# A three-layer transformer block on 8 cores: projections and attention scores from split fp32r to plain float32, four heads in row tiles of 32 rows

### What is the reference?

```python
# x (32,256,256), cond_1024 (32,256), ctx_1024 (32,77,256); 16 heads of 16, d_ff 1024, all float32
xn = _adaln(x, noise_emb, ln1_w, ln1_b)           # layer norm, gain and offset from cond @ w.T
q, k, v = jnp.split(xn @ qkv_w.T, 3, axis=-1)
q = _rope(q.reshape(B, L, N_HEADS, HEAD_DIM)); k = _rope(k.reshape(B, L, N_HEADS, HEAD_DIM))
x = x + _attn(q, k, v) @ sa_out_w.T               # softmax(q k / 4) v, 256 x 256 for each head
xn = _adaln(x, noise_emb, ln2_w, ln2_b)
q = _rope((xn @ q_w.T).reshape(...)); k = _rope((context @ k_w.T).reshape(...)); v = (context @ v_w.T).reshape(...)
x = x + _attn(q, k, v) @ ca_out_w.T               # 256 x 77 for each head
xn = _adaln(x, noise_emb, ln3_w, ln3_b)
x = x + (gelu(xn @ ffn_w1.T + ffn_b1) @ ffn_w2.T + ffn_b2)
```

### What was edited?

Projections, context projections and output projections are plain float32 products, and their weights are used as loaded; only the feed forward keeps split fp32r. The stacks of queries and keys hold plain float32, 16 rows for the dimensions of a head in tiles of 32 rows, four heads side by side, with the row of the maxima (and of ones) as the last row of each tile. Queries and keys of one sequence are scattered by 4 transfers (2 in cross attention) in place of 12 (6), and no stack rows are cleared. Stacks and rotated queries and keys alternate between two buffers. The maxima are turned and sent into the stack in two halves of eight heads. The rotation has one addition in place of a subtraction and an addition. Banks, slots of the probabilities and the order of all lists are new; the warm-up products between the first steps fall from 54 to 7.

```diff
-NPAIR = H // 2
-SROW = P // 2
+QROW = 32
+NQ = P // QROW
+NCOL = H // NQ
...
 HIGHS = {
-    "act": (("k", 0), ("ck", 0), ("sa", 0), ("w2", 2), ("w2", 0), ("w2", 1),),
-    "dve": (("q", 0), ("v", 0), ("cv", 0), ("cq", 0), ("ca", 0), ("w1", 3), ("w1", 0), ("w1", 2), ("w2", 3),
-             ("w1", 1),),
+    "act": (("w2", 1), ("w2", 3), ("w1", 3), ("w1", 2),),
+    "dve": (("w1", 1), ("w2", 2), ("w2", 0), ("w1", 0),),
 }
 LOWS = {
-    "dve": (("q", 0), ("v", 0), ("cv", 0), ("w1", 3), ("w1", 2), ("w2", 3), ("w2", 1),),
-    "pool": (("k", 0), ("ck", 0), ("sa", 0), ("cq", 0), ("ca", 0), ("w1", 0), ("w2", 2), ("w2", 0), ("w1", 1),),
+    "dve": (("w2", 3), ("w1", 3), ("w2", 0),),
+    "pool": (("w2", 1), ("w1", 2), ("w1", 0), ("w1", 1), ("w2", 2),),
 }
...
-            stack_keys_high(0, 1); stack_keys_high(0, 0); stack_keys_low(0, 0); stack_queries_high(0, "A", "q", 0)
-            stack_queries_low(0, "A", "q", 0); stack_keys_low(0, 1); stack_queries_low(0, "A", "q", 1)
...
+            ones_rows(1); stack_queries(0, "A", "q", 0); stack_queries(0, "A", "q", 1); stack_keys(0, 0)
+            stack_keys(0, 1); max_rows(0, "A", 0); stack_context_keys(1); stack_keys(1, 0); stack_keys(1, 1)
...
             def rotation(src, width, out, sin_signal, sin_value, rot_signal):
-                v.tensor_tensor(out, src, cosv, ALU.mult)
-                v.tensor_tensor(src, src, sinv, ALU.mult).then_inc(sin_signal, 1)
+                v.tensor_tensor(out, src, rope_t[:, 0:1, 0:width].to_broadcast([P, 2, width]), ALU.mult)
+                v.tensor_tensor(src, src, rope_t[:, 1:3, 0:width], ALU.mult).then_inc(sin_signal, 1)
                 dve.wait_ge(*sin_value)
-                v.tensor_tensor(out[:, 0, :], out[:, 0, :], src[:, 1, :], ALU.subtract).then_inc(rot_signal, 1)
-                v.tensor_tensor(out[:, 1, :], out[:, 1, :], src[:, 0, :], ALU.add).then_inc(rot_signal, 1)
+                v.tensor_tensor(out, out, src[:, ::-1, :], ALU.add).then_inc(rot_signal, 1)
...
+            def plain_turned(o, x_, w, width, f):
+                return split_product(o, [(w[:, c, f * P:(f + 1) * P], x_[:, c, 0:width]) for c in range(NC)])
+
+            def plain_rows(o, x_, w, rows):
+                return split_product(o, [(x_[:, c, rows], w[:, c, 0:D]) for c in range(NC)])
...
             def project(bt, n):
                 s, w = ("B", "cq") if n == "c" else ("A", n)
-                pe.wait_ge(*tlo_done[s].at(bt))
+                pe.wait_ge(*t_done[s].at(bt))
                 weights(w, bt)
                 o = fill(f"P{n}", bt)
                 for f in range(2):
-                    last = turned(o[:, f * L:(f + 1) * L], t_hi[s], t_lo[s], w_[w], L, f)
+                    last = plain_turned(o[:, f * L:(f + 1) * L], t_f[s, bt % 2], wp[w], L, f)
                 last.then_inc(proj[n].sem, 1)
...
-                o = [fill(f"Ascore{2 * k + par}", bt) for par in range(2)]
+                o = [fill(f"Ascore{NQ * k + i}", bt) for i in range(NQ)]
                 for j in range(2):
-                    for par in range(2):
-                        r = slice(SROW * par, SROW * (par + 1))
-                        last = mm(o[par][:, j * L:(j + 1) * L], q_st[f"A{bt % 2}"][r, 2 * c + j, t * P:(t + 1) * P],
-                                  k_st[bt % 2][r, 2 * c + j, :], start=True, stop=True)
+                    for i in range(NQ):
+                        r, c = slice(QROW * i, QROW * i + LAST), 2 * h + j
+                        last = mm(o[i][:, j * L:(j + 1) * L], q_st[f"A{bt % 2}"][r, c, t * P:(t + 1) * P],
+                                  k_st[bt % 2][r, c, :], start=True, stop=True)
...
-            def shifted_self(bt, pair):
-                if pair == 0:
-                    pe.wait_ge(*m_rows["A"].at(bt))
-                o = [fill(f"Ashift{2 * pair + par}", bt) for par in range(2)]
+            def shifted_self(bt, c):
+                if c % 2 == 0:
+                    pe.wait_ge(*m_rows["A", c // 2].at(bt))
+                if c == 0 and bt < 2:
+                    pe.wait_ge(ones_ready[bt], 16)
+                o = [fill(f"Ashift{NQ * c + i}", bt) for i in range(NQ)]
...
-            norm_product(0); norm_transpose(0, "A"); norm_product_turn(0); keep_warm(0, 13); project(0, "k")
-            keep_warm(1, 5); project(0, "q"); project_values(0); project_context_keys(0); project_context_keys(1)
...
+            norm_product(0); norm_transpose(0, "A"); norm_product_turn(0); keep_warm(0, 7); project(0, "q")
+            project(0, "k"); project_context_keys(0); project_context_values(0); project_context_values(1)
...
```

More of the change, by code:

```diff
@@ L70 @@
[L70 to L76, removed]
+    "A0": (0, 0, 0, 0),
+    "A1": (1, 1, 1, 1),
+    "A2": (2, 2, 2, 2),
+    "A3": (3, 3, 3, 3),
+    "A4": (4, 4, 4, 4),
+    "A5": (5, 5, 5, 5),
+    "A6": (6, 6, 6, 6),
+    "A7": (7, 7, 7, 7),
+    "A8": (0, 0, 0, 0),
+    "A9": (1, 1, 1, 1),
+    "A10": (2, 2, 2, 2),
+    "A11": (3, 3, 3, 3),
+    "A12": (4, 4, 4, 4),
@@ L77 @@
+    "A13": (5, 5, 5, 5),
+    "A14": (6, 6, 6, 6),
+    "A15": (7, 7, 7, 7),
+    "B0": (0, 0, 0, 0),
+    "B1": (1, 1, 1, 1),
+    "B2": (2, 2, 2, 2),
+    "B3": (3, 3, 3, 3),
+    "B4": (4, 4, 4, 4),
+    "B5": (5, 5, 5, 5),
+    "B6": (6, 6, 6, 6),
+    "B7": (7, 7, 7, 7),
 }
 BANKS = {
[L80 to L87, removed]
@@ L140 @@
[L140 to L153, removed]
+    "AlnT": (1, 7, 6, 0),
+    "AmT0": (6, 0, 2, 5),
+    "AmT1": (1, 6, 4, 2),
+    "AoT": (4, 0, 4, 5),
+    "Aon0": (5, 0, 3, 2),
@@ new lines @@
+    "Aon1": (2, 6, 7, 4),
+    "Aout": (7, 3, 1, 7),
+    "Apv0": (5, 1, 7, 6),
+    "Apv1": (2, 3, 2, 5),
+    "Ascore0": (1, 2, 3, 3),
+    "Ascore1": (3, 7, 5, 5),
+    "Ascore2": (4, 4, 0, 4),
+    "Ascore3": (6, 0, 6, 6),
+    "Ascore4": (0, 3, 7, 2),
+    "Ascore5": (5, 1, 2, 6),
+    "Ascore6": (2, 2, 3, 0),
+    "Ascore7": (1, 7, 5, 7),
+    "Ascore8": (0, 6, 4, 0),
+    "Ascore9": (3, 1, 6, 3),
+    "Ascore10": (5, 3, 2, 7),
+    "Ascore11": (2, 5, 7, 1),
+    "Ascore12": (7, 6, 0, 4),
@@ new lines @@
+    "Ascore13": (0, 1, 5, 6),
+    "Ascore14": (3, 3, 4, 5),
+    "Ascore15": (5, 2, 1, 0),
+    "Ashift0": (6, 0, 6, 3),
+    "Ashift1": (4, 4, 2, 4),
+    "Ashift2": (1, 6, 7, 2),
+    "Ashift3": (2, 1, 3, 6),
+    "Ashift4": (7, 3, 2, 5),
+    "Ashift5": (0, 0, 0, 0),
+    "Ashift6": (6, 4, 7, 3),
+    "Ashift7": (3, 7, 1, 1),
+    "Ashift8": (5, 1, 3, 7),
+    "Ashift9": (4, 0, 1, 0),
+    "Ashift10": (0, 4, 5, 6),
+    "Ashift11": (6, 6, 4, 2),
+    "Ashift12": (1, 1, 1, 5),
+    "Ashift13": (5, 3, 5, 7),
@@ new lines @@
+    "Ashift14": (2, 0, 2, 0),
+    "Ashift15": (4, 5, 4, 6),
+    "BlnT": (2, 2, 2, 7),
+    "BmT0": (3, 4, 0, 3),
+    "BmT1": (4, 3, 6, 3),
+    "BoT": (5, 1, 4, 2),
+    "Bon0": (3, 3, 2, 7),
+    "Bon1": (2, 2, 1, 0),
+    "Bout": (6, 3, 0, 7),
+    "Bpv0": (0, 5, 7, 5),
+    "Bpv1": (2, 0, 1, 2),
+    "Bscore0": (5, 3, 6, 6),
+    "Bscore1": (7, 2, 1, 1),
+    "Bscore2": (0, 4, 3, 4),
+    "Bscore3": (2, 1, 4, 3),
+    "Bscore4": (3, 6, 1, 0),
+    "Bscore5": (1, 1, 3, 2),
+    "Bscore6": (4, 3, 2, 3),
@@ new lines @@
+    "Bscore7": (5, 4, 4, 6),
+    "Bshift0": (3, 6, 6, 4),
+    "Bshift1": (7, 1, 1, 5),
+    "Bshift2": (2, 4, 7, 7),
+    "Bshift3": (0, 0, 5, 0),
+    "Bshift4": (7, 0, 0, 2),
+    "Bshift5": (5, 2, 6, 3),
+    "Bshift6": (6, 7, 1, 7),
+    "Bshift7": (1, 5, 4, 1),
+    "ClnT": (0, 2, 3, 3),
+    "F0": (5, 6, 0, 1),
+    "F1": (2, 3, 1, 4),
+    "F2": (0, 1, 5, 3),
+    "F3": (2, 5, 2, 6),
+    "Fout0": (5, 4, 7, 5),
+    "Fout1": (7, 6, 0, 2),
+    "Gctk0": (5, 0, 0, 0),
+    "Gctk1": (0, 0, 0, 0),
@@ L170 @@
+    "Pk": (4, 7, 3, 5),
+    "Pq": (3, 1, 7, 7),
+    "Pv": (2, 4, 5, 1),
 }
@@ L198, in at, with __init__, sem_of @@
         return self.sem, v
+class Alternating:
+    def __init__(self, even, odd):
+        self.events = (even, odd)
+    def sem_of(self, batch):
+        return self.events[batch % 2].sem
+    def at(self, batch, k=None):
+        return self.events[batch % 2].at(batch // 2, k)
 class Reuse:
@@ L248, in layer_kernel @@
         stage, w_lo = overlaid("stage", "w_lo", [P, total])
[L251 to L263, removed]
+        w_plain = sb("w_plain", [P, sum(cols for n, cols, _ in sources if n not in PIECES)])
+        lnw_s = [sb(f"lnw_s{k}", [P, NC, 2 * D]) for k in range(3)]
+        gb_t = sb("gb_t", [P, P])
+        kx_c = sb("kx_c", [P, 2, LCA])
+        ctx_f = sb("ctx_f", [P, NC, LCA])
+        t_hi = sb("t_hi", [P, NC, L], f32r)
+        t_c, t_lo = overlaid("t_c", "t_lo", [P, NC, L])
         h_f, h_lo = overlaid("h_f", "h_lo", [P, NRING, 2, L])
@@ L373, in layer_kernel @@
             bank_ends += [(f"{s}on{t}", on_done[s], t + 1) for t in range(NT)]
-            bank_ends += [(f"{s}oT", olo_done[s], 1), (f"{s}out", res_done[s], 1), (f"{s}mT", m_copied[s], 1)]
+            bank_ends += [(f"{s}oT", ot_done[s], 1), (f"{s}out", res_done[s], 1)]
+            bank_ends += [(f"{s}mT{h}", m_copied[s], h + 1) for h in range(2)]
```

(159 more changed lines are left out.)

761 lines of the change are left out of this document (239 added, 522 removed), and 4 rows, old and new, of the table XN_USE.

### Where does the old version spend its time?

One profiled execution on the slowest core, in us unless ns is written; L12 is line 12 of the kernel. 1 busy time (PEld: TensorE's weight loads), 2 busy tenths in 40 slices (PEclk: granted clock), 3 DMA queues, 4 the chain that ended last, 5 costly groups with the idle time before them and its releaser, 6 DMA issues.

```text
span 229.4 us, 5126 instructions; the slowest of 8 cores (223.0 to 229.4 us)
## 1 busy us (share of the span) xinstructions
PE 204.8 (89%) x1865; PEld 167.0 (73%) x1865; DVE 166.3 (73%) x388; ACT 127.7 (56%) x235; POOL 65.0 (28%) x83
## 2 busy tenths in 40 slices
PE   7499788949698889889999999999998899999995
PEld 3298686736367647776776777589976898799995
DVE  7279769989588939986599969969675644555553
ACT  8933503025845792356669598975586047856340
POOL 6145406032433430422012212315360135404000
PEclk9799979985979999996899999999999679999999
DMA  4942797637700450426000130040004100010101
GB/s 104 307 145 68 205 253 240 185 99 191 294 4 9 124 156 4 137 73 193 24 4 9 46 99 1 14 137 3 6 7 124 62 3 6 3 47 0 47 2 46
DMA packets 16404, 19.97 MB, mean 87 GB/s; under 512 B 1916, under 2 KB 14428, under 8 KB 16092
## 3 DMA queue, kind: packets, MB, share of 16 engines
q1 hardware_dynamic: 14684, 15.06, 22.3%
q10 hardware_dynamic: 1696, 4.59, 6.7%
HBM read 7.57 MB, written 1.05 MB: 38 GB/s over the span
## 4 chain that ended last, share of the span: by engine, by line
PE 56%; DVE 13%; DMA 9%; ACT 8%; SPq 7%; issue 4%; POOL 1%; ACTq 1%; DVEq 0%
PE bank L1234 22%; PE bank L1461 9%; PE bank L1411 8%; SPq L454 7%; DMA stage<-in_w 4%; PE bank L1362 4%; DVE mx_A L1019 4%; PE bank L1258 3%; PE bank L1344 2%; PE bank L1375 2%; PE bank L1430 2%; PE bank L1288 2%; PE bank L1388 2%; ACT k_st_A L690 2%; DVE bank L977 1%
## 5 line engine op out<-in xcount | busy, mean ns | idle before, releaser
L782 ACT ACTIVATE probs<-bank 128x512 f32<-128x512 f32 (+1 forms) x96 | 50.2, 601 | 15.8 <-PE bank L1375 9.3
L1019 DVE TENSOR_REDUCE mx_A<-bank 128x2 f32<-128x512 f32 x64 | 39.4, 679 | 5.1 <-PE bank L1344 5.1
L810 ACT ACTIVATE h_f<-bank,small_t 128x256 f32<-128x256 f32 x32 | 13.4, 470 | 25.0 <-PE bank L1234 21.7
L1344 PE MATMUL bank<-k_st_A,q_st_A 64*128 64x256 f32 x128 | 14.9, 339 | 7.6 <-DMA q_st_A<-rot_h_q 2.1
L611 POOL TENSOR_TENSOR w_lo<-stage,w_hi 128x512 fp32r<-128x512 f32 x9 | 12.0, 1329 | 34.0 <-ACT w_hi L709 18.0
L1411 PE MATMUL bank<-probs,v_a 128*32 128x256 f32 x256 | 20.0, 437 | 1.1 <-ACT probs L782 0.7
L1234 PE MATMUL bank<-t_hi_C,w_hi 128*128 128x256 f32 x64 | 19.8, 309 | 0.0
L1344 PEld LDWEIGHTS bank<-k_st_A,q_st_A 64*128 64x128 f32 x128 | 10.4, 208 | 12.4 <-issue 3.9
L1234 PE MATMUL bank<-t_lo_C,w_hi 128*128 128x256 f32 x64 | 18.8, 294 | 0.0
L1461 PE MATMUL bank<-w_hi,h_hi 128*128 128x256 f32 x64 | 18.8, 294 | 0.0
L1234 PE MATMUL bank<-t_hi_C,w_lo 128*128 128x256 f32 x64 | 18.7, 293 | 0.0
(11 more groups left out here) (183 smaller groups left out, 534.8 us busy)
## 6 DMA issues: line engine op xcount, KB each, us to landing
k_st_A<-rot_h_k SPq DMA_DIRECT2D x16, 128.0 KB, 2.3
q_st_A<-rot_h_q SPq DMA_DIRECT2D x16, 128.0 KB, 2.3
stage<-in_w ACTq DMA_DIRECT2D x2, 1024.0 KB, 10.3
q_st_B<-rot_h_c SPq DMA_DIRECT2D x16, 128.0 KB, 2.3
k_st_A<-rot_c_k SPq DMA_DIRECT2D x8, 128.0 KB, 2.2
q_st_A<-rot_c_q SPq DMA_DIRECT2D x8, 128.0 KB, 2.3
lnw_s<-in_lnw ACTq DMA_DIRECT2D x2, 512.0 KB, 6.5
q_st_B<-rot_c_c SPq DMA_DIRECT2D x8, 128.0 KB, 2.2
```

The costliest lines, as they stand in the source:

```text
L782: s_.activation(probs[0:rows, PROBS[f"{s}{k}"][bt], :], bank(f"{s}shift{k}", bt)[0:rows, :], ACT.Exp, scale=SCALE).then_inc(p_done[s].sem, 1)
L810: s_.activation(h_f[:, ring(bt, k), j, :], bank(f"F{k}", bt)[:, j * L:(j + 1) * L], ACT.Gelu, bias=b1_t[:, 2 * k + j:2 * k + j + 1]).then_ ...
L1019: v.reduce_max(mx["A"][:, t, par, pair:pair + 2], bank(f"Ascore{k}", bt).rearrange("p (a n) -> p a n", a=2), AX.X).then_inc(mx_done["A"].s ...
L1344: last = mm(o[par][:, j * L:(j + 1) * L], q_st[f"A{bt % 2}"][r, 2 * c + j, t * P:(t + 1) * P], k_st[bt % 2][r, 2 * c + j, :], start=True, ...
```

### How long did it take before?

| | before |
|---|---|
| median of 3 runs | 233.64 us (231.99 to 234.44) |
| the profiled execution's own time | 231.22 us |
| its span on the slowest core (core 3), others | 229.4 us, 223.0 to 227.3 us |
| mean granted TensorE clock, by core | 0.933 to 0.962 (core 3: 0.933) |
| TensorE busy | 204.8 us, 89%, 1865 instructions |
| VectorE busy | 166.3 us, 73%, 388 instructions |
| ScalarE busy | 127.7 us, 56% |
| GpSimd busy | 65.0 us, 28% |
| chain that ended last, by engine | PE 56%, DVE 13%, DMA 9%, ACT 8%, SP queue 7% |

### Did it help?

Run time went down by 7.6%.

The changed kernel takes 215.79 us (median of 4 runs, 214.33 to 216.31) against 232.81 us on the same chip (231.0 to 234.44). That is 17 us less; the ratio is 0.9237, with a 95% interval of 0.9154 to 0.932, or 7.6% faster. The forecast was 227 us, 2.8% faster.

The account below looks back on a forecast made before the run. TensorE was taken to bound the kernel: 204.8 + 14 = 219 us busy, with 8 us idle instead of 25 a span near 227, less 4 for the clock 223, hence time 227 us; 80% range 215 to 240.

Parts of the forecast that it names:

- TensorE bounds the kernel: Whole kernel before: TensorE sets the time, busy for 204.8 of 229.4 us.
- A plain projection product costs 0.45 us in place of 0.36: Projections, 256 columns: plain product 0.45 us, split 0.36; +9 us for 96 products, +1 for the context.
- Scores in four row tiles run at the rate of four column tiles, 0.125 us a product: Scores in 32-row tiles: the weighted values' rate, 0.125 us against 0.08; +11 us self attention, about +5 cross.
- The strongest fear: Scores: row tiles miss the column tiles' rate; 0.2 us a product adds 19 us, time 243 us; slower by over 1%: 0.23.
- TensorE has 14 us more to do: TensorE's busy time: added products less 47 warm-up products (-12 us), from 204.8 to 219 us at the clock of before.
- Idle time falls from 25 to 8 us: TensorE's waits: no operand split, fewer issues, maxima in halves; most of 10.4 us between 25 and 75 us gone.
- The first self scores were to start 7 us sooner: Start of the kernel: first scores some 7 us sooner, with 4 issues for queries and keys, not 12.
- VectorE and ScalarE were to lose 20 and 10 us: VectorE and ScalarE: with no operand of these layers split, they lose some 20 and 10 us.
- The clock gives back 4 us: TensorE's clock, 0.80 between 50 and 75 us: fewer idle gaps give back about 4 us.
- The time lies 4 us above the slowest core's span: End of the sum: span 223 us, time 227 us.

### Why the forecast had the direction right and the size too small

The main cause of the outcome is that TensorE waits less, and that its clock no longer falls behind the waits. In the mean of the cores its idle time falls from 24.9 to 10.4 us, which is the whole fall of the mean span, 14.4 us. Its busy time stays at 201 us, since two things cancel: it has 9 us more to do, and it does it at a clock of 0.995 and not 0.949, which gives 9 us back.

- **TensorE bounds the kernel: right.** Its share of the chain that ended last went from 56% to 87%.
- **A plain projection product costs 0.45 us in place of 0.36: right for one product.** It takes 0.455. Put alone into the kernel before, the plain projections made TensorE busy 8.7 us longer and the kernel 3.7% slower, 239.7 us. The gain of the change isn't in the arithmetic of the projections.
- **Scores in four row tiles run at the rate of four column tiles, 0.125 us a product: nearly right.** With 256 columns they take 0.135. The strongest fear, that weight loads of 128 columns would hold them to 0.2 us and the kernel to 243 us, did not come true (on the forecast's own terms 0.2 us would have given 227 + 19 = 246 us): 32 instructions of 77 columns, each with such a load, start within 1.06 us, 0.033 us apart, while one load lasts 0.19 us. The Trainium skill, TensorEngine Tiling (Array Packing), Key Properties, says that different tiles can execute weight loads and matmuls in parallel; the trace agrees with these 0.033 us.
- **TensorE has 14 us more to do: too much, it has 9.** This is one of the two steps that failed, and it missed by as much as the clock did. Told as work at 2.4 GHz, in the mean of the cores: projections and context 7 us more (forecast 10), self-attention scores 9 (11), cross-attention scores 3 (5), the dropped warm-up products 11 less (12), all else 1 more (none). The products of the kernel before were priced too low, from stretches in which they stand closest: there a split product costs 0.38 us and not 0.36, and a score product of 64 rows 0.096 us and not 0.08. In cross attention the scores with queries along partitions, 77 columns each, cost 8.3 us in place of 7.9; the added work is in the turned ones, 8.2 us in place of 5.3.
- **Idle time falls from 25 to 8 us: nearly right**, 10.4 in the mean of the cores and 12.0 on the slowest. The first self scores were to start 7 us sooner, and in the mean of the cores they start at 22.5 us in place of 29.8. VectorE and ScalarE were to lose 20 and 10 us and lost 27 and 12. With three transfers in place of one for each scatter, and nothing else changed, idle was back at 23.7 us and the time at 239.1 us. With the splits back as unused work it was 32.9 us, and 251.8 us. So in the order of the changed kernel the gain needs both, fewer transfers and no splits. One alone, 4 transfers in place of 12 in the kernel before, made that kernel 2.4% faster, 225.0 us.
- **The clock gives back 4 us: this is the other step that failed, it gave back 9.** I sized it from one stretch, 50 to 75 us, where the clock was 0.80. The list of the cores showed more: the kernel before had a mean clock of 0.933 to 0.962. Summed over stretches of 2 us, each core of it ran short of the upper level by 9.4 to 15.4 us in all, 12.2 in the mean, and 10.2 of that fell into TensorE's busy time; in the changed kernel 0.9 did. With these terms the sum is 14.5 us for less idle time, 9 for the clock and 9 against them for work: 14 to 15 us, as the mean span fell, while the forecast had 17, 4 and 14.
- **The time lies 4 us above the slowest core's span: too much, it lies 1.8 above.** The changed kernel took 215.8 us with a span of 214.0, and the profiled execution of the kernel before 231.2 us with 229.4. The forecast took the 4 us from a median and a span of different executions.

That the clock follows the waits was shown directly. Three waits of 3 us, set into the changed kernel with the same instructions, added 8.3 us of idle time and 5.4 us of busy time, and on one core 16 instructions that took 1.07 us ahead of such a wait took 1.93 us behind it. So 1 us of added idle time cost about 1.65 us. By the Trainium skill, TensorE: Matmul & The Clock Gate, HAM oscillation, a kernel whose transfers keep TensorE waiting falls back to the lower level again and again. In the example of the Trainium skill the waits last some 3 to 5 us; this case agrees already with shorter ones, with 0.50 granted behind a wait of 2.02 us in the kernel before.

What stays open: how the 14.5 us of idle time divide between fewer transfers, fewer splits and the new order. Each of the two parts put back alone costs more than the whole gain, and one taken out of the kernel before alone gives a third of it, so they don't add up; the order was not tried by itself, nor were the plain scores in four row tiles. Nor is it shown which waits lower the clock: in the kernel before it also fell near 104 us behind three waits of 0.3 to 0.5 us, and in the changed kernel it did not fall behind one of 1.4 us. Filling the gaps of the kernel before with unused products did not help (237.8 us against 230.8), so this way its loss by the clock was not taken back.

### What carries over to other kernels?

Before a clock term is sized, take for every core the span times what its mean granted clock lacks to 1: here 0.051 of 226 us, some 12 us, 10 of them in busy time, and they went with the waits. Price the work of the kernel before by its whole groups and not by the stretch in which its products stand closest. A wait of TensorE of 3 us is to be priced at more than its length: here three of them, 9 us in all, made the mean span 13.8 us longer. And count the issues on a queue that feeds TensorE: at 0.6 us each, eight more per sequence (and four in cross attention) stood in the chain again and, with the clock, cost 23 us, while plain projections, put alone into the kernel before, cost 9 us.

### What did the runs show that I had not expected?

- Plain float32 in four row tiles of 31 rows with 77 columns: 32 instructions, each with a weight load of 128 columns, in 1.06 us.
- Two more transfers per scatter in the changed kernel, into tiles nobody reads: 23 us, where I expected 3 to 6.
- A hole of 3 us doesn't always lower the clock: the second of three did so on four of eight cores, the third on all eight.
- The work of TensorE, with its time at 1.2 GHz counted by half, is 200 us in the changed kernel at a mean clock of 0.995, 0.971 and 0.953 alike, so all that its busy time grew by, up to 9 us, is the clock.
